# Transposing the next query block's row tiles in pairs between gate blocks, with one pair of weight casts moved

## The edit

In `ffn_order`, query blocks 0 to 2: the four tiles of the next query block stood together between hb 2 and hb 3; now two of them stand behind hb 1 and two behind hb 2. In ScalarE's program the two casts of hb 3 stood behind the copy of tile 7; now they stand behind that of tile 5.

```diff
     for qb in range(4):
-        order += [("f", hb, qb) for hb in range(H0 - 1)]
-        if qb < 3:
-            order += [("x", 4 * qb + 4 + k) for k in range(4)]
-        order.append(("f", H0 - 1, qb))
+        for hb in range(H0):
+            order.append(("f", hb, qb))
+            if hb in (1, 2) and qb < 3:
+                order += [("x", 4 * qb + 2 * hb + 2 + k) for k in range(2)]
...
                         cast(0, 1)
                         cast(1, 0)
                         cast(1, 1)
-                    if x == 7:
+                    if x == 5:
                         cast(3, 0)
                         cast(3, 1)
```

## The computation

```python
# x: (2, 8192, 1024) f32; Wq, Wk, Wv: 1024 x 1024; w_gate, w_up: 3072 x 1024 int32; w_down: 1024 x 3072 int32
xn = layernorm(x)
s = softmax(causal((xn @ Wq) @ (xn @ Wk).T) / 32) @ (xn @ Wv)
h = silu(xn @ (w_gate / 127).T) * (xn @ (w_up / 127).T)
g = silu(h @ (w_down / 127).T)
return x + s * g
```

## Where the time went without the edit

| | |
|---|---|
| time, median of 3 runs | 1215.51 us (1214.85 to 1219.64) |
| time of the profiled execution | 1215.52 us |
| span of its slowest core | 1214.0 us (all cores 1210.8 to 1214.0) |
| TensorE busy | 1181.1 us (97%) |
| VectorE busy | 479.3 us (39%) |
| ScalarE busy | 341.1 us (28%) |
| DMA, mean | 134 GB/s |

### One profiled run, no edit

The page is one execution under the profiler, slowest core; times in us unless marked ns, Lnnn a source line. Parts: engine busy times, 40 slices in busy tenths (PEclk is TensorE's granted clock), DMA queues, the critical chain, the costliest instruction groups (busy, mean ns, idle before and its releaser), DMA issues.

```text
span 1214.0 us, 18925 instructions; the slowest of 8 cores (1210.8 to 1214.0 us)
## 1 busy us (share of the span) xinstructions
PE 1181.1 (97%) x6304; PEld 569.6 (47%) x6304; DVE 479.3 (39%) x730; ACT 341.1 (28%) x498; POOL 95.2 (8%) x172
## 2 busy tenths in 40 slices
PE   4899999999999999999999999999999999999997
PEld 2444444444444444444444444444454454444443
DVE  5553434344432222222223334443444444444445
ACT  3422222222222211221223332333332332333331
POOL 2221211111110001111000000000000000000000
PEclk9899999999999999999999999999999999999999
DMA  9779999549433852956545764232034035365541
GB/s 285 212 210 196 168 224 234 128 104 256 105 75 79 136 99 79 270 155 165 142 136 114 97 159 135 62 97 61 9 79 139 10 87 139 63 167 143 159 122 70
DMA packets 64461, 163.01 MB, mean 134 GB/s; under 512 B 7280, under 2 KB 7280, under 8 KB 62832
## 3 DMA queue, kind: packets, MB, share of 16 engines
q1 hardware_dynamic: 58752, 138.73, 41.9%
q0 software_dynamic: 5616, 23.07, 12.5%
HBM read 134.51 MB, written 50.33 MB: 152 GB/s over the span
## 4 chain that ended last, share of the span: by engine, by line
PE 91%; DMA 6%; ACT 1%; SPq 1%; DVE 1%; issue 1%; DVEq 0%; ACTq 0%
PE ps L1053 19%; PE ps L1026 19%; PE ps L977 14%; PE ps L930 11%; PE ps L937 11%; PE ps L1077 5%; PE ps L963 5%; DMA xn_s<-xnr 4%; PE pst L1037 3%; PE ps L948 2%; PE pst L912 2%; DMA wgi<-wgu 2%; SPq L365 1%; PE pst L1065 1%; ACT xnq L816 0%
## 5 line engine op out<-in xcount | busy, mean ns | idle before, releaser
L1053 PE MATMUL ps<-xbuf,pT 128*128 128x512 bf16 x1088 | 246.6, 379 | 1.3 <-DVE oacc L746 1.3
L1026 PE MATMUL ps<-kbuf,qt 128*128 128x512 bf16 x1088 | 246.4, 379 | 0.0
L930 PE MATMUL ps<-xnq,wgu_b 128*128 128x512 bf16 x768 | 184.8, 384 | 6.1 <-ACT wgu_b L796 3.2
L937 PE MATMUL ps<-xnq,wgu_b 128*128 128x512 bf16 x768 | 183.3, 382 | 0.0
L977 PE MATMUL ps<-wd_b,hact 128*128 128x512 bf16 x768 | 168.2, 379 | 1.2 <-DVE hact L681 1.2
L1026 PEld LDWEIGHTS ps<-kbuf,qt 128*128 128x128 bf16 x1088 | 106.0, 98 | 126.4
L879 ACT ACTIVATE pT<-pst 128x1024 bf16<-128x1024 bf16 (+1 forms) x72 | 70.4, 978 | 326.1 <-PE pst L1037 326.1
L1053 PEld LDWEIGHTS ps<-xbuf,pT 128*128 128x128 bf16 x1088 | 103.4, 98 | 112.8 <-issue 1.4
L681 DVE TENSOR_TENSOR hact<-silu,ps 128x512 bf16<-128x512 bf16 x96 | 65.6, 687 | 202.2 <-PE ps L937 200.7
L704 DVE TENSOR_REDUCE mx<-ps 128x1 f32<-128x1024 f32 (+1 forms) x72 | 83.9, 1166 | 110.8 <-PE ps L1026 109.2
L937 PEld LDWEIGHTS ps<-xnq,wgu_b 128*128 128x128 bf16 x768 | 75.7, 99 | 92.6 <-issue 3.5
(11 more groups left out here) (50 smaller groups left out, 670.9 us busy)
## 6 DMA issues: line engine op xcount, KB each, us to landing
xst<-xo SPq DMA_DIRECT2D x48, 512.0 KB, 6.4
kbuf<-kT_s SPq DMA_DIRECT2D x64, 256.0 KB, 5.7
xbuf<-xn_s SPq DMA_DIRECT2D x64, 256.0 KB, 5.6
xn_s<-xnr SPq DMA_DIRECT2D x48, 256.0 KB, 6.6
kT_s<-kst SPq DMA_DIRECT2D x48, 256.0 KB, 5.8
wgu_b<-wgu POOLq DMA_DIRECT2D x20, 512.0 KB, 12.4
xst<-xq SPq DMA_DIRECT2D x16, 512.0 KB, 15.1
xres<-xq SPq DMA_DIRECT2D x16, 512.0 KB, 6.0
```

The source lines that it names most:

```text
L930: ins = t.matmul(ps[:, lo:lo + 512], wgu[:, hb % WG, 0, c, :], xnq[:, 4 * qb:4 * qb + 4, c, :], start=(c == 0), stop=(c == DC - 1))
L937: ins = t.matmul(ps[:, lo + 512:lo + 1024], wgu[:, hb % WG, 1, c, :], xnq[:, 4 * qb:4 * qb + 4, c, :], start=(c == 0), stop=(c == DC - 1))
L1026: ins = t.matmul(sc[:, 512 * i:512 * (i + 1)], qt[grp][:, tile % 4, c, :], kbuf[slot][:, :, c, :], start=(c == 0), stop=(c == DC - 1))
L1053: ins = t.matmul(ps[:, 2048 + hf * 512:2048 + (hf + 1) * 512], pT[:, n % 2, 4 * i + jj, :], xbuf[slot][:, jj, hf * 512:(hf + 1) * 512], st ...
```

## Timing with the edit

Change in run time: -0.23%.

The changed kernel takes 1215.23 us (median of 21 runs; lowest 1212.51), the kernel before 1217.23 us over as many runs beside it. The ratio is 0.9977 with a 95% interval of 0.9966 to 0.9988: 2.8 us faster, where 1207.2 us had been forecast. The time lies outside the range that was given (1204.5 to 1211.5). The ratio is taken over undisturbed executions alone, so it is not quite that of the two medians.

A forecast was written before the change was run, and what follows sets the result against it. TensorE, busy for 97% of the span, was taken to bound the kernel. Query block 0 (3.2 to 6 us) plus query blocks 1 and 2 (2.8) gave 6.0 to 8.8 us saved: 1207.2 us predicted, likely 1204.5 to 1211.5.

The forecast's parts named there:

- Block 3 of query block 0 starts near 35.7 us, behind tile 7's normalization: Query block 0: block 3 can start near 35.7 us instead of 38.73, tile 7's rows being written from 34.36 to 35.15.
- Whether the clock would hold: Gap of some 1.7 us before block 3: query block 1 starts 6 us sooner if the clock holds, 3.2 if it falls.
- Four tiles by twos save 1.4 us in each of query blocks 1 and 2: Query blocks 1 and 2: four tiles in a row cost 3.29 us, by twos about 1.9; 2.8 us saved in both.
- The sum is 6.0 to 8.8 us: First 80 us: gains of query blocks 0 to 2 together, 8.8 us with a warm clock, 6.0 with a cold one.
- lower sum: First 80 us with a cold clock: 3.2 us from query block 0 and 2.8 from blocks 1 and 2, given as 6.0.
- The normalizing and the stores are paced by TensorE's own progress and move along with it: Behind query blocks 0 to 2: normalizing and stores should come sooner along with TensorE; no size of its own.
- The way to a slower kernel: At 166.79 us: transfers holding VectorE come no sooner, TensorE's 1.48 us wait grows by all won, clock cools; 1219 us, slower 0.04.

## Afterwards

### Why the prediction was wrong: right about the opening, wrong about what followed it

The change brought 2.8 us instead of 8.3 (ratio 0.9977) because the 7.4 us won in the first 80 us were mostly given back between 145 and 170 us. TensorE there waited for VectorE, by 2.3 to 5.5 us on seven cores (0 to 1.5 before), and VectorE for stores of row tiles, which have four buffers only and whose transfers shared the DMA engines with GpSimd's weight loads. That is shown by two runs. With four of those loads moved ahead of the crowded stretch, the changed kernel took 1207.53 us against 1215.16 of the kernel before, while the same edit in the kernel before was worth 1.0 us, not clear of noise. And with the burst of weight loads held for one block (3.45 us), which saves no byte, it took 1207.44.

- *Block 3 of query block 0 starts near 35.7 us, behind tile 7's normalization.* Right: 35.87 on the profiled core, after a wait of 2.04 us for it. Whether the clock would hold was left open. It held on six cores, where the block took 3.45 us, and on two it did not: 5.14 us, less than the 6.27 taken over from the trace before. (The forecast also has a small slip: 35.7 and 6.27 make 41.97, which is 3.0 us before 45.00 and not 3.2, so its lower sum would be 5.8.)
- *Four tiles by twos save 1.4 us in each of query blocks 1 and 2.* Right: a pair costs 0.89 us, so 1.5 us saved each time.
- *The sum is 6.0 to 8.8 us.* Right as far as it reaches, to 80 us: the cores come to query block 3 sooner by 6.4 to 9.0 us. The core that never had to wait later ended 8.9 us sooner than before.
- *The normalizing and the stores are paced by TensorE's own progress and move along with it.* This is the step that failed. The issue is paced by TensorE; the landing is not. The DMA engines are full from about 75 to 160 us, and once the burst of weight loads flows SyncE's queue, which carries the stores, gets about a quarter of them. The change brought the weight burst forward by 6.6 us on the profiled core, but the stores by 5.2 only, since the transposes that it made shorter stood between the two. That cut the stores' lead from 9.85 to 8.40 us. The normalization of row tile 23, which stood behind one of the stores, came 3 us sooner in the mean, not 7.4. With query block 2 alone put back to its old order the lead was as before, and the kernel took 1208.57 us, 6.0 below the kernel before: the 1.4 us given up there bought back over 4. The lead is not all: it was 8.4 us on every core, yet tile 23 was normalized between 153.5 and 164.2 us on the eight, and one core never had to wait for VectorE there. What sets the cores apart is open.
- *The way to a slower kernel: the transfers that hold VectorE come no sooner, the wait grows by all that was won and cools the clock, 1219 us.* The mechanism was named, with a chance of 4% for its outcome. It happened in part: the waits grew from 0 to 1.5 us per core to 0 to 5.5, and the clock fell after most of the long ones (two blocks of 5.1 us instead of 3.45 on the slowest core). The mechanism deserved far more weight than that. The trace before showed it: VectorE waited 3.38 to 8.74 us (6.5 in the mean) for the store that tile 23 needs, and where that wait was 7.69, 7.88 and 8.74 us TensorE waited 0.44, 0.63 and 1.48. So TensorE, with three accumulator sets, bridged some 7.25 us, and little was left for arriving 7 us early at transfers that full DMA engines deliver. The longest of these waits, on the core of the page:

```profile
165.24 0.81 DVE L658 TENSOR_SCALAR xnr<-xst,mv,rstd 128x1024 bf16<-128x1024 f32 x1 [8.74 <-DMA xn_s<-xnr]
```

How far the landing follows the lead was over-estimated before the runs: 3 to 3.5 us were expected for 1 us. Counted from each core's first store of its own rows, tile 23 was normalized after 90.3 us in the mean before the change and after 93.3 with it, 3.0 us later for a lead 1.45 us shorter. With query block 2 in its old order it was 89.6, and with the burst held for one block 85.0; both are upper bounds, since one or two cores no longer waited. That is 2.1, at least 2.5 and at least 2.4 us for 1 us of lead, from one profiled execution each.

### What to carry to other kernels

Before counting a gain made early in a kernel, look at the first stretch behind it in which the DMA engines are full, and ask whether the data that is needed there will also come earlier; where data today lands just as it is needed, work that arrives sooner only waits longer for it. When work is brought forward, compare by how much each queue's start moves: a burst on one queue that moves more than the transfers it competes with takes their lead away. If the gain does vanish so, the order and time of the competing loads is the thing to change: here, holding the weight burst for one block, 3.45 us, brought 7.7 us in place of 2.8.

### What the runs showed of the hardware that was not expected

Two busy queues shared the DMA engines by packets, not by time or bytes: 310 packets of GpSimd's queue against 325 of SyncE's in 10 us, but 73.8% of the engines' time against 30.4%. GpSimd's loads, which are cast from 32 to 16 bits on the way, took 2.5 times as long per packet there, and 2.5 to 3.9 times in the stretches from 90 to 140 us. Their packets also held more (3.7 KB against 2.6); which of the two makes them slow is not shown. SyncE's loads and stores fell from about 0.3 MB per us to under 0.1 for as long as this went on, and where the core's own tiles had been stored in 5.0 us each (median, core 2 before, 70 to 80 us), a store of the same 256 KB issued at 80 to 90 us in the changed kernel took 45.2. In this stretch SyncE was held in the issue itself, 10.42 us for one load in the changed kernel and 11.66 in the kernel before; that its queue had no room left is a reading that no row shows.

TensorE's granted clock fell after some short waits and not after others of nearly equal length. In the changed kernel the block behind a wait of 1.97 us on core 2 took 5.14 us (mean granted clock 0.67) instead of 3.45 (1.00); behind 1.95 us on core 4 and 2.34 us on core 3 it took 3.45. On cores 2 and 4 a longer wait had gone before by about 14.5 us. In the opening the clock fell behind the wait of 2.04 us for tile 7 on core 2, and held behind 2.04 on core 3 and 2.14 on core 6. The length of the wait alone does not decide it.
